# Side work of a 64-step recurrence placed in other thirds of its steps

## The chip, the cores and the metric

The kernel runs on the 8 cores of one Trainium2 chip. Each core computes 4 of the 32 sequences and talks to no other core. The metric is the device time of the slowest core in microseconds, as the median of the runs of a measurement.

## The reference

`reference(x, ctx, mask, weights)` takes `x` and `ctx` of 32 sequences x 64 steps x 128 features. Eight residual blocks follow each other, and every one but the seventh reads a layer norm of `x` as its first input:

```
x = x + L0_xattn(norm(x), ctx)   # 16-head attention over 64 keys
x = x + L0_ffn(norm(x))          # low rank, gelu
x = x + L1_xattn(norm(x), ctx)   # an LSTM of 64 steps; each step attends over ctx
x = x + L1_ffn(norm(x))          # 8 experts, the best one, and a shared one
x = x + L2_xattn(norm(x), ctx)   # mLSTM, 4 heads: running sum and maximum of gates
x = x + L2_ffn(norm(x))          # quantised linear, convolution over time, silu, linear
x = x + L3_xattn(ctx, ctx, norm(x))  # 16 heads, 5 sampled keys and values per query
x = x + L3_ffn(norm(x))          # 8 experts, the best two, and a shared one
```

In the third block the attention output of step t-1 is an input of the gates of step t:

```
gates = W_x xn[t] + W_a attn[t-1] + W_h h + b
c, h  = cell(gates, c)
attn[t] = tanh(W_out [softmax(q(h) . ctx) ctx, h] + b_out)
```

The other blocks mostly go over all steps at once, so their work for early steps can run while the recurrence is at later steps.

## The kernel before, in words

Everything is held transposed: 128 features on the partitions, 4 sequences x 64 steps = 256 columns. The engines TensorE (PE), VectorE (DVE), ScalarE (ACT) and GpSimd (POOL) each have one written order of instructions and wait for each other on counting semaphores.

**Three parts.** First the first attention block and feed-forward block run for steps 0 to 15 alone. Then come the 64 steps of the recurrence, `for t in range(T)`. Then the rest of the blocks for all steps that are not done yet. The diff touches what lies beside the recurrence, and that alone.

**One step** is a chain through three engines. PE adds the product with the last attention output to the gates (L814) and begins the next step's gates (L800, L802). ACT takes tanh (L875), DVE forms the cell (L859 to L861), ACT takes tanh of it (L877), DVE forms the hidden state (L864). PE multiplies it with the keys (L825), DVE takes the maximum (L866), ACT the exponentials (L879), DVE transposes them (L868), PE sums (L838) and multiplies with the values (L845), ACT takes tanh (L882), and DVE transposes the result (L871), which the next L814 waits for.

**Thirds.** Into this chain each engine puts side work at three places, by calling `meanwhile(3 * t)`, `meanwhile(3 * t + 1)` and `meanwhile(3 * t + 2)`. Third 0 lies, on PE, ahead of L825, where PE waits for the hidden state; on DVE behind L864. Third 1 lies on PE ahead of L838, where PE waits for the exponentials; on DVE ahead of L871. Third 2 lies at the end, on PE between L845 and the next step's L814, on DVE between L871 and the next L859. A place is written as (step, third) here, or as its number 3 x step + third. A stream of side work is a generator which yields the number of the place before each piece (`in_thirds`).

**The timetable.** `units_early` gives the places of the first attention and the first feed-forward block for steps 16 to 31 (part 1) and 32 to 63 (part 2); attention is done in rounds h of 16 steps, and rounds 2 and 3 make part 2. `A1_PLACES` and `A1_COPIES` give the places where PE projects keys, queries and values for the rounds 2 and 3 in six pieces (L293, 32 small matmuls each) and where DVE copies each piece out of bank 6 (L376). `prepare_tensor` and `prepare_vector` hold preparations for the sampled attention: `d7_pre_tensor` (L1678) multiplies the context with the key weights and then with the value weights, half the sequences at a time; `d7_pre_vector` (L1684) adds the bias; `b6_weights` (L1519 to L1523) rounds two weight matrices. `units_beside` gives the places of the fourth to sixth block for steps 0 to 32, from place 99 on: `norm4`, the experts `mix4`, `norm5`, the mLSTM `lstm5`, the norm of its heads `heads5`, `norm6`, `ffn6`, `norm7`.

**Norms beside the recurrence** (`lnc_...`). PE centres (L197), ACT squares (L214), PE averages (L201, key "v"), DVE adds epsilon (L223, key "v"), POOL takes the inverse root by two Newton steps in nine small instructions (L234 to L239), PE spreads it (L209, key 1, behind a wait for POOL), ACT copies (L216), DVE multiplies (L228).

**POOL's order** is written by hand in the block `gpsimd`, and its end is

```
            d7_setup_gpsimd(pool)
            later_gpsimd(pool)
```

where `d7_setup_gpsimd` waits for the keys and then for the values of `d7_pre_vector` and copies each into a table in two instructions (L1714):

```
            for s, (rows, ready) in enumerate(((d7_kr, d7_kr_ready), (d7_vr, d7_vr_ready))):
                pool.wait_ge(ready, 1)
```

and `later_gpsimd` begins with the Newton steps of `norm4`.

**Fills.** Where PE has no side work in a third 0 it runs 4 matmuls on zeros ahead of it (`FILL_BEFORE`), and where it has none in a third 2 it runs 3 behind it (`FILL_AFTER`), L808. Where it has work there are none, unless the place is in the table `SHORT`, which then gives their number.

Of the kernel before, what the change touches and what calls it, by code (L numbers as in the profile page):

```python
# [78 lines left out]
def build(nc, w, mask, out):  # L79
    ctx = ExitStack()  # L80
    with ctx:
# [466 lines left out]
        def units_early():  # L548
# [8 lines left out]
            for part in (1, 2):  # L557
                if part == 2:
                    last = A1_COPIES[-1]
                for h in ROUNDS[part]:  # L560
                    put((2, [("values", h)]), (0, [("scores", h)]), (1, [("max", h, 0)]), (2, [("max", h, 1), ("sub", h, 0)]), (0, [("sub", h, 1)]), (1, [("exp", h), ("copied", h)]), (2, [("sums", h)]),
# [8 lines left out]
        A1_PLACES = (9, 15, 21, 26, 30, 39)  # L570
        A1_COPIES = (10, 16, 22, 26, 34, 40)
# [53 lines left out]
        def early_tensor(pe):  # L625
            u = EARLY
            for part in (1, 2):
                t0, t1 = RANGE_0[part]
                for h in ROUNDS[part]:
                    yield u["values", h]  # L630
                    a1_turn_values(pe, h)
# [9 lines left out]
                for which in (1, 2):  # L641
# [3 lines left out]
                    if which == 1:  # L645
                        yield from f2_tensor(pe, u, part)

# [1241 lines left out]
        def units_beside():  # L1889
# [3 lines left out]
            def put(stage, *groups):  # L1893
# [3 lines left out]
            norm, norm_heads = ((1, (0,)), (2, ("v",)), (2, (1,))), ((2, (0, "v")), (2, (1,)))  # L1897
# [5 lines left out]
                (1, [("pick", 0)]), (2, [("pick", 1), ("pick", 2), ("pick", 3)]), (0, [("pick", 4), ("pick", 5), ("pick", 6), ("bias", 0)]), (1, [("pick", 7), ("causal", 0)]),  # L1903
                (2, [("pick", 8), ("bias", 1), ("exp", 0)]), (0, [("causal", 1)]), (1, [("c", 0), ("exp", 1)]), (2, ["en", ("c", 1)]),
                (0, [("sums", 0), ("sums", 1)]), (1, ("absn", "n")), (2, [("inverse", 0)]), (0, [("inverse", 1)]), (1, ("h",)))
            put("heads5", *norm_heads)
# [37 lines left out]
        for part in (1, 2):  # L1944
            SHORT[EARLY["p", part]] = SHORT[EARLY["out", part]] = 2
            for which in (1, 2):
                SHORT[EARLY["var", part, which]] = SHORT[EARLY["done", part, which]] = 1
        for stage in ("norm4", "norm5", "norm7"):
# [115 lines left out]
        def prepare_tensor(pe):  # L2064
# [3 lines left out]
            for at, which, half in ((92, 0, 0), (93, 0, 1), (95, 1, 0), (96, 1, 1)):  # L2068
# [3 lines left out]
        def prepare_vector(dve):  # L2072
# [14 lines left out]
            yield 95  # L2087
            d7_pre_vector(dve, 0)
            yield 96
            b6_weights(dve, 1, 0)  # L2090
            yield 97
            b6_weights(dve, 1, 1)
            yield 98
            d7_pre_vector(dve, 1)
            yield 100
            b6_weights(dve, 1, 2)
# [92 lines left out]
        def _(pe):  # L2189
# [11 lines left out]
            rest, meanwhile, pending = in_thirds(merged(early_tensor(pe), project_tensor(pe), prepare_tensor(pe)), later_tensor(pe, 0))  # L2201
# [162 lines left out]
```

## Time and profile before

| | us |
|---|---|
| median of 3 runs | 512.03 (510.63 to 513.22) |
| profiled execution | 512.46 |
| its span, slowest core (core 2) | 510.9 |
| spans of all cores | 505.5 to 510.9 |
| PE busy | 402.8 (79%) |
| DVE busy | 275.9 (54%) |
| ACT busy | 165.6 (32%) |
| POOL busy | 57.4 (11%) |
| mean granted PE clock, core 2 | 0.810 |

A span goes from the first instruction of a core to its last. The granted clock is the share of full speed that TensorE was given; where it is 0.50 the engine runs at 1.2 GHz, where it is 1.00 at 2.4 GHz. In the views below a timeline row is: start, duration, engine, line, operation, what is written <- what is read, shapes, count, and in brackets the idle time before it with what ended it.

### The profile page before, as it was taken

The page shows a single profiled execution, that of the slowest core. Times are in us where ns is not written, and L with a number is a line of the kernel's source. Part 1 is how long each engine was busy: PE and PEld are TensorE (multiplying, and loading weights), DVE is VectorE, ACT ScalarE, POOL GpSimd, SP SyncE. Part 2 cuts the span into 40 slices and gives each one's busy share as a digit, 9 for nine tenths or more (in the row PEclk, how much of TensorE's full clock was granted, in tenths as well). Part 3 has the DMA queues.
Part 4 walks back from the last instruction along what each step waited for, and adds up shares of the span by engine and source line. Part 5 has one row for each costly group of instructions (what it writes and reads, how often), then busy time and mean ns, then how long its engine had stood idle before and what let it go on. Part 6 is the DMA issues. An engine that isn't in the chain of part 4 may idle for free.

```text
span 510.9 us, 18284 instructions; the slowest of 8 cores (505.5 to 510.9 us)
## 1 busy us (share of the span) xinstructions
PE 402.8 (79%) x7787; PEld 267.6 (52%) x7787; DVE 275.9 (54%) x1066; ACT 165.6 (32%) x587; POOL 57.4 (11%) x183
## 2 busy tenths in 40 slices
PE   3567978898788888799989888877797646767697
PEld 2455455554445454566665544435676534444475
DVE  2312555556665656667754655664363474474454
ACT  2034343322443332333332322433133432443011
POOL 1630014131111024200020011000000000000000
PEclk9995697857999897989985777995696556777699
DMA  7100233333320000000000000000000000000000
GB/s 230 60 4 1 82 115 109 90 91 96 92 65 3 1 3 4 3 2 3 4 3 3 3 3 1 3 4 0 2 1 1 2 1 0 1 3 2 0 1 11
DMA packets 3825, 14.04 MB, mean 27 GB/s; under 512 B 544, under 2 KB 672, under 8 KB 3488
## 3 DMA queue, kind: packets, MB, share of 16 engines
q1 hardware_dynamic: 3744, 12.87, 8.6%
q8 instruction: 62, 1.02, 0.8%
q14 instruction: 19, 0.16, 0.1%
HBM read 12.73 MB, written 0.13 MB: 25 GB/s over the span
## 4 chain that ended last, share of the span: by engine, by line
PE 49%; DVE 26%; ACT 15%; issue 8%; DMA 2%; POOL 0%; SPq 0%; POOLq 0%; DVEq 0%
PE ps L808 6%; PE ps L814 5%; PE ps L825 4%; PE ps L845 4%; ACT l_p L879 4%; PE ps L293 3%; PE ps L988 3%; DVE l_pt L868 3%; PE ps L997 2%; DVE l_uv L859 2%; ACT l_tt L875 2%; PE ps L975 2%; DVE l_ct L861 2%; DVE l_tt L860 2%; ACT l_tc L877 2%
## 5 line engine op out<-in xcount | busy, mean ns | idle before, releaser
L808 PE MATMUL ps<-l_fill 128*128 128x384 bf16 x229 | 61.2, 389 | 1.8 <-DVE m_l L1244 1.3
L879 ACT ACTIVATE l_p<-ps,l_nmax 128x65 f32<-128x65 f32 x64 | 20.3, 317 | 53.7 <-DVE l_nmax L866 53.5
L825 PE MATMUL ps<-l_cq,l_hm 128*4 128x64 f32 x512 | 20.7, 239 | 20.1 <-DVE l_hm L864 19.7
L859 DVE SCALAR_TENSOR_TENSOR l_uv<-l_tt 128x64 f32<-128x64 f32 x64 | 15.0, 234 | 38.0 <-ACT l_tt L875 37.8
L808 PEld LDWEIGHTS ps<-l_fill 128*128 128x128 bf16 x229 | 21.4, 110 | 22.8 <-issue 15.2
L882 ACT ACTIVATE l_y<-ps,l_rcp 128x32 f32<-128x32 f32 x64 | 18.4, 288 | 41.6 <-PE ps L845 39.9
L875 ACT ACTIVATE l_tt<-ps 128x96 f32<-128x96 f32 x64 | 16.1, 251 | 48.5 <-PE ps L814 48.0
L800 PE MATMUL ps<-pack_lstm,xn 128*4 128x128 f32 x512 | 30.2, 314 | 1.2 <-DVE xn L182 1.2
L814 PE MATMUL ps<-pack_lstm,l_attn 128*4 128x128 f32 x504 | 28.8, 306 | 2.5 <-DVE l_attn L871 1.5
L830 PE MATMUL ps<-pack_lstm,l_hm 128*32 128x128 f32 x512 | 30.4, 312 | 0.3 <-issue 0.3
L835 PE MATMUL ps<-pack_lstm,l_hm 128*4 128x128 f32 x504 | 29.2, 307 | 0.0
L867 DVE TENSOR_TENSOR l_ch<-l_cw,ps 128x256 f32<-128x256 f32 x64 | 27.0, 422 | 4.1 <-PE ps L830 4.1
L877 ACT ACTIVATE l_tc<-l_ct 128x4 f32<-128x4 f32 x64 | 13.1, 205 | 45.2 <-DVE l_ct L861 45.2
L866 DVE TENSOR_REDUCE l_nmax<-ps 128x1 f32<-128x65 f32 x64 | 14.4, 225 | 23.0 <-PE ps L825 22.4
L871 DVE STREAM_TRANSPOSE l_attn<-l_y 128x32 f32<-128x32 f32 x64 | 13.5, 211 | 21.4 <-ACT l_y L882 20.6
L177 DVE RECIPROCAL ln_r<-ln_r 128x124 f32<-128x124 f32 (+3 forms) x9 | 9.3, 1031 | 28.4 <-ACT ln_r L174 28.4
L845 PE MATMUL ps<-l_ch,l_pt 128*4 128x32 f32 x1024 | 20.6, 201 | 4.9 <-DVE l_pt L868 0.4
L234 POOL TENSOR_SCALAR lnc_y<-lnc_v 64x2 int32<-64x2 int32 (+3 forms) x9 | 1.7, 188 | 199.0 <-DVE lnc_v L223 199.0
L838 PE MATMUL ps<-l_sum,pack_lstm 128*4 128x1 f32 x512 | 13.8, 165 | 11.3 <-ACT l_p L879 11.2
L825 PEld LDWEIGHTS ps<-l_cq,l_hm 128*4 128x4 f32 x512 | 7.0, 84 | 29.2 <-DVE l_hm L864 28.5
L838 PEld LDWEIGHTS ps<-l_sum,pack_lstm 128*4 128x4 f32 x512 | 7.3, 85 | 27.8 <-ACT l_p L879 25.7
L1076 ACT ACTIVATE mx_th<-ps 128x248 f32<-128x248 f32 (+1 forms) x18 | 8.8, 487 | 39.8 <-PE ps L988 39.5
(377 smaller groups left out, 882.5 us busy)
## 6 DMA issues: line engine op xcount, KB each, us to landing
pack_moe<-in_moe SPq DMA_DIRECT2D x16, 433.0 KB, 3.7
pack_lstm<-in_lstm SPq DMA_DIRECT2D x1, 1634.5 KB, 13.6
pack_attn<-in_attn SPq DMA_DIRECT2D x1, 1048.5 KB, 8.5
pack_mid<-in_mid SPq DMA_DIRECT2D x2, 485.5 KB, 3.5
pack_mid<-in_mid SPq DMA_DIRECT2D x2, 485.0 KB, 3.7
pack_first<-in_first SPq DMA_DIRECT2D x1, 448.0 KB, 3.9
pack_ffn<-in_ffn SPq DMA_DIRECT2D x1, 402.5 KB, 9.3
out_x<-pack_first SPq DMA_DIRECT2D x1, 128.0 KB, 1.8
```

What stands on the lines that cost most here:

```text
L800: nc.tensor.matmul(g[32 * j:32 * j + B], xn[:, t:TOK:T], w_x[:, j, :], start=True, stop=False)
L808: nc.tensor.matmul(ps[:, SC, 128:128 + FILL], l_fill16[:, 0:128], l_fill16[:, 0:FILL], start=True, stop=True)
L814: mm = nc.tensor.matmul(g[32 * j:32 * j + B], l_attn[:, t - 1, 0:B], w_a[:, j, :], start=False, stop=True)
L825: mm = nc.tensor.matmul(score[32 * j:32 * j + B, 0:T], l_hm[:, cut(j, B)], l_cq[:, cut(j, T)], start=False, stop=True)
L830: mm = nc.tensor.matmul(hpart[t % 2][32 * b:32 * b + 32], l_h[:, b:b + 1].broadcast_to([128, 32]), v["wout_h"], start=True, stop=True)
L835: nc.tensor.matmul(g[32 * j:32 * j + B], l_h, w_h[:, j, :], start=False, stop=False)
L845: mm = nc.tensor.matmul(ctxt[t % 2][32 * j:32 * j + B], l_pt[:, 32 * k:32 * k + B], l_ch[:, k, cut(j, 32)], start=k == 0, stop=k == 1)
L859: nc.vector.scalar_tensor_tensor(l_uv[:, :, :], l_tt[:, 0:2, :], 1.0, l_tt[:, 2:5:2, :], ALU.add, ALU.mult).wait_op(l_tanh_ready, t + 1, G ...
L867: nc.vector.tensor_tensor(l_ch[:, :, :], l_cw[:, :, :], spread(hpart[t % 2], 1, 2), ALU.add).wait_op(l_hp_ready, t + 1, GE).then_inc(l_ch_ ...
L875: nc.scalar.activation(l_tt[:, 0:3, :].rearrange("p a b -> p (a b)"), gates_of(t)[:, 0:96], ACT.Tanh, scale=0.5).wait_op(l_gates_ready, t ...
L877: nc.scalar.activation(l_tc[:, :], l_ct[:, 0:B], ACT.Tanh, scale=0.5).wait_op(l_ct_ready, t + 1, GE).then_inc(l_tc_ready, 1)
L879: nc.scalar.activation(l_p[:, :], score, ACT.Exp, bias=l_nmax[:, :], accum_out=l_sum[:, :]).wait_op(l_max_ready, t + 1, GE).then_inc(l_exp ...
```

## The change

No instruction of the blocks is added or taken away but fills. Places move:

- On PE the transposes of round 2's values go from place 41 = (13,2) to place 36 = (12,0), behind the last product of the feed-forward block. The places of the fifth and sixth projection go from 30 and 39 to 29 and 32, those of their copies from 34 and 40 to 29 and 32.
- In the mLSTM the nine picks (L1387, L1391) leave the places with third 1: 0 goes from 148 to 149, 3 from 149 to 150, 6 from 150 to 152, 7 from 151 to 152, 8 from 152 to 153. The second reciprocal goes from 159 to 158, beside the first; the product behind it from 160 to 159. The norm of the heads centres at 160 and no longer at 161.
- The key products go from 92 and 93 to 93 and 96, the value products from 95 and 96 to 99 and 102. DVE adds the bias of the keys at 97 and not at 95, that of the values at 103 and not at 98. Three of the weight roundings move by one place.
- `SHORT` loses the two fills at place 36 and gains one fill each at 161 and 164.
- PE's later stream is merged with the early ones by place, and no longer chained behind them.

```diff
             for part in (1, 2):
-                if part == 2:
-                    last = A1_COPIES[-1]
                 for h in ROUNDS[part]:
-                    put((2, [("values", h)]), (0, [("scores", h)]), ...
+                    if h != ROUNDS[2].start:
+                        put((2, [("values", h)]))
+                    put((0, [("scores", h)]), ...
-        A1_PLACES = (9, 15, 21, 26, 30, 39)
-        A1_COPIES = (10, 16, 22, 26, 34, 40)
+        A1_PLACES = (9, 15, 21, 26, 29, 32)
+        A1_COPIES = (10, 16, 22, 26, 29, 32)
...
                     if which == 1:
                         yield from f2_tensor(pe, u, part)
+                        if part == 1:
+                            a1_turn_values(pe, ROUNDS[2].start)
...
-                (1, [("pick", 0)]), (2, [("pick", 1), ("pick", 2), ("pick", 3)]), (0, [("pick", 4), ("pick", 5), ("pick", 6), ("bias", 0)]), (1, [("pick", 7), ("causal", 0)]),
-                (2, [("pick", 8), ("bias", 1), ("exp", 0)]), (0, [("causal", 1)]), (1, [("c", 0), ("exp", 1)]), (2, ["en", ("c", 1)]),
-                (0, [("sums", 0), ("sums", 1)]), (1, ("absn", "n")), (2, [("inverse", 0)]), (0, [("inverse", 1)]), (1, ("h",)))
-            put("heads5", *norm_heads)
+                (2, [("pick", 0), ("pick", 1), ("pick", 2)]), (0, [("pick", 3), ("pick", 4), ("pick", 5), ("bias", 0)]), (1, [("causal", 0)]),
+                (2, [("pick", 6), ("pick", 7), ("bias", 1), ("exp", 0)]), (0, [("pick", 8), ("causal", 1)]), (1, [("c", 0), ("exp", 1)]), (2, ["en", ("c", 1)]),
+                (0, [("sums", 0), ("sums", 1)]), (1, ("absn", "n")), (2, [("inverse", 0), ("inverse", 1)]), (0, ("h",)))
+            put("heads5", *norm)
...
-            SHORT[EARLY["p", part]] = SHORT[EARLY["out", part]] = 2
+            SHORT[EARLY["p", part]] = SHORT[EARLY["out", 2]] = 2
-        for stage in ("norm4", "norm5", "norm7"):
+        for stage in ("norm4", "norm5", "heads5", "norm7"):
...
-            for at, which, half in ((92, 0, 0), (93, 0, 1), (95, 1, 0), (96, 1, 1)):
+            for at, which, half in ((93, 0, 0), (96, 0, 1), (99, 1, 0), (102, 1, 1)):
...
-            yield 95
-            d7_pre_vector(dve, 0)
             yield 96
             b6_weights(dve, 1, 0)
             yield 97
+            d7_pre_vector(dve, 0)
+            yield 98
             b6_weights(dve, 1, 1)
-            yield 98
+            yield 101
+            b6_weights(dve, 1, 2)
+            yield 103
             d7_pre_vector(dve, 1)
-            yield 100
-            b6_weights(dve, 1, 2)
...
-            rest, meanwhile, pending = in_thirds(merged(early_tensor(pe), project_tensor(pe), prepare_tensor(pe)), later_tensor(pe, 0))
+            rest, meanwhile, pending = in_thirds(merged(early_tensor(pe), project_tensor(pe), prepare_tensor(pe), later_tensor(pe, 0)))
```

## Rows read from the trace of the kernel before

**Rows 1.** The head of the page: span of the slowest core.
```profile
span 510.9 us, 18284 instructions; the slowest of 8 cores (505.5 to 510.9 us)
```

**Rows 2.** Windows of core 2: span, busy us per engine (count), PE clock, DMA.
```profile
53.30:346.00 292.70, 250.82 (x5631) 154.21 (x5630) 178.02 (x790) 100.27 (x458) 40.59 (x141) 0.86 0.12 34
```

**Rows 3.** The same view cut at the end of each step's L871, nine stretches.
```profile
109.54:114.31 4.77, 4.65 (x141) 3.24 (x140) 2.42 (x12) 1.24 (x6) 3.39 (x15) 0.50 0.36 96
114.31:120.56 6.25, 5.62 (x112) 3.15 (x112) 2.95 (x14) 1.45 (x7) 2.68 (x8) 0.50 0.24 71
...
191.35:197.93 6.58, 6.44 (x100) 3.84 (x99) 3.09 (x15) 1.50 (x7) 3.62 (x6) 0.58 0.02 5
...
280.46:285.40 4.94, 4.62 (x84) 3.24 (x83) 2.74 (x14) 1.48 (x7) 0.00 (x0) 0.68 0.01 3
285.40:290.52 5.12, 4.96 (x80) 2.25 (x79) 3.07 (x14) 1.65 (x9) 0.00 (x0) 0.65 0.00 0
...
299.05:305.23 6.18, 5.45 (x97) 2.99 (x96) 2.23 (x11) 1.61 (x8) 1.78 (x9) 0.52 0.00 1
305.23:310.23 5.00, 4.70 (x80) 2.90 (x81) 2.79 (x14) 1.70 (x8) 0.25 (x2) 0.50 0.02 3
310.23:315.58 5.35, 4.91 (x84) 2.47 (x82) 2.40 (x11) 1.51 (x7) 1.48 (x8) 0.75 0.01 3
...
319.90:324.17 4.27, 3.66 (x83) 2.28 (x82) 2.89 (x14) 1.51 (x7) 0.00 (x0) 1.00 0.01 4
```

**Rows 4.** Timeline of POOL, 203 to 211 us: value table, then norm4.
```profile
203.46 1.77 POOL L1714 TENSOR_SCALAR d_kvb<-shared 64x256 f32<-64x256 f32 x2 [2.41 <-DVE shared L1684]
207.35 0.19 POOL L234 TENSOR_SCALAR lnc_y<-lnc_v 66x2 int32<-66x2 int32 x1 [2.13 <-DVE lnc_v L223]
...
210.11 0.19 POOL L239 TENSOR_TENSOR lnc_y<-lnc_t,lnc_y 66x2 f32<-66x2 f32 x1
```

**Rows 5.** Timeline of DVE and PE, 202 to 212 us.
```profile
202.65 0.65 DVE L1684 TENSOR_TENSOR shared<-ps,pack_mid 128x512 f32<-128x512 f32 x1
...
210.52 0.17 DVE L869 RECIPROCAL l_rcp<-ps 128x1 f32<-128x1 f32 x1
210.78 0.63 PE L209 MATMUL ps<-pack_first,lnc_y 66*128 66x66 f32 x4
```

**Rows 6.** Timeline of PE and DVE, 190 to 194 us.
```profile
190.68 1.11 PE L209 MATMUL ps<-pack_first,lnc_y 64*128 64x64 f32 x4
191.73 1.12 PE L1678 MATMUL ps<-pack_mid,pack_first 128*64 128x128 f32 x8
192.13 0.29 DVE L228 TENSOR_TENSOR xn<-ps,ln_r 128x128 f32<-128x128 f32 x1 [0.78 <-ACT ln_r L216]
...
193.21 0.61 PE L814 MATMUL ps<-pack_lstm,l_attn 128*4 128x128 f32 x8
```

**Rows 7.** Timeline of PE and DVE, 89 to 115 us.
```profile
89.83 1.08 PE L293 MATMUL ps<-xn,pack_attn 128*32 128x32 f32 x64
...
90.97 0.42 DVE L376 TENSOR_TENSOR shared<-ps,pack_attn 128x256 f32<-128x256 f32 x1 [0.38 <-PE ps L293]
...
105.13 0.82 PE L808 MATMUL ps<-l_fill 128*128 128x384 bf16 x2
...
114.63 0.69 PE L338 MATMUL ps<-pack_first,shared 128*128 128x128 f32 x2
```

**Rows 8.** Timeline of PE, DVE and ACT, 283 to 301 us.
```profile
283.71 0.69 PE L1387 MATMUL ps<-l_nm,pack_mid 4*128 4x66 f32 x2
...
286.53 1.46 PE L808 MATMUL ps<-l_fill 128*128 128x384 bf16 x4
...
294.71 0.52 DVE L1446 RECIPROCAL l_n<-l_n 128x66 f32<-128x66 f32 x1
...
295.59 0.23 DVE L859 SCALAR_TENSOR_TENSOR l_uv<-l_tt 128x64 f32<-128x64 f32 x1 [0.36 <-ACT l_tt L875]
...
299.15 0.28 ACT L214 ACTIVATE ln_q<-ps 128x132 f32<-128x132 f32 x1 [0.35 <-PE ps L197]
...
300.09 0.60 PE L814 MATMUL ps<-pack_lstm,l_attn 128*4 128x128 f32 x8
```

More of the change, by code:

```diff
@@ L557, in units_early @@
             for part in (1, 2):
-                if part == 2:
-                    last = A1_COPIES[-1]
                 for h in ROUNDS[part]:
-                    put((2, [("values", h)]), (0, [("scores", h)]), (1, [("max", h, 0)]), (2, [("max", h, 1), ("sub", h, 0)]), (0, [("sub", h, 1)]), (1, [("exp", h), ("copied", h)]), (2, [("sums", h)]),
+                    if h != ROUNDS[2].start:
+                        put((2, [("values", h)]))
+                    put((0, [("scores", h)]), (1, [("max", h, 0)]), (2, [("max", h, 1), ("sub", h, 0)]), (0, [("sub", h, 1)]), (1, [("exp", h), ("copied", h)]), (2, [("sums", h)]),
                         (0, [("inverse", h)]), (2, [("turn", h)]), (0, [("attend", h)]))
@@ L629, in early_tensor @@
                 for h in ROUNDS[part]:
-                    yield u["values", h]
-                    a1_turn_values(pe, h)
+                    if h != ROUNDS[2].start:
+                        yield u["values", h]
+                        a1_turn_values(pe, h)
                     yield u["scores", h]
@@ L1895, in put @@
                 u[stage], last = placed(last, *groups)
-            norm, norm_heads = ((1, (0,)), (2, ("v",)), (2, (1,))), ((2, (0, "v")), (2, (1,)))
+            norm = (1, (0,)), (2, ("v",)), (2, (1,))
             put("norm4", *norm)
```

## The prediction

> **What bounds the kernel now.** I read the spans and clocks of the cores first, then the windows by part, then the windows by step, and at last the timelines of the steps that stand out. Of the span of 510.9 us [rows 1] the recurrence takes 292.70 us [rows 2]; the diff touches nothing before or behind it. The windows cut at the end of each step's L871 show what a step costs: an ordinary one takes 4.27 us with the clock at 1.00 [rows 3], though PE is busy 3.66 us of it. The step is a chain of latencies, and side work in it is free as long as it fits its third. So I price each edit by the stretch in which it lies, against 4.27 us. The stretch called t here goes from the end of step t-1's L871 to the end of step t's; the work of place (t-1,2) therefore lies in stretch t. Rows 3 hold the stretches 13, 14, 31, 50, 51, 54, 55, 56 and an ordinary one. Nearly all long ones have a granted clock near 0.50, the lower of its two levels (1.2 GHz).
>
> **Values and projections, steps 9 to 14.** The projection at (8,2) took 1.08 us and its copy 0.42 us, and the copy waited for PE [rows 7]. The two moved pairs now do this at (9,2) and (10,2), each beside another DVE instruction of the feed-forward block, and three fills go there. Bounds: a gain of 0.3 us where slow fills were in the way, a loss of 0.3 us for each copy that pushes L859; I take 0. At (12,0) two fills (0.82 us) go and two transposes (0.69 us) come [rows 7]: -0.1 us. At (13,0) a projection of 1.08 us goes and four fills come; four took 1.46 us at the low clock [rows 8], and stretch 13 is at 0.50 [rows 3]. The difference is 0.38: +0.4 us, or 0 if the clock is up. At (13,2) the transposes stood between L209 and the next L814, at 114.63, in a stretch of 6.25 us: -0.7 us, their whole 0.69. Sum: -0.4 us; bounds -2.0 (the clock comes back a step or two earlier) and +0.8 (both copies show, the clock falls earlier).
>
> **Key and value products, steps 30 to 33.** Stretch 31 takes 6.58 us [rows 3]. L209 ends at 191.79, the first key product runs 191.73 to 192.85, fills follow, L814 starts at 193.21 [rows 6]. With the product gone, L814 still has to wait for L228, which ends at 192.42 and which the code makes PE wait for ahead of step 31. About 192.5: -0.7 us. A core with a quick L209 gains nearly nothing here, which is the other bound. Then the second product, the bias and the roundings are spread: the bias of 0.65 us [rows 5] no longer sits in a third 2 of stretches 32 and 33, but sits ahead of L871 in step 32. I take -0.2 us, bounds -0.5 and +0.3. In the third 0 of the steps 33 and 34 a product stands for four fills, and PE waits there: 0.
>
> **The wait that is added.** This is the term that decides. The bias of the values moves from (32,2) to (34,1). POOL's order is not changed: it waits for the values, copies them (1.77 us), and only then begins the Newton steps of `norm4`, which took from 207.35 to 210.30 [rows 4]. PE spreads their result at (34,2), and did so at 210.78, 0.5 us after POOL was done [rows 4, 5]. Now DVE starts the bias after L869 of step 34, at 210.6. It takes 0.65 us [rows 5] and ends at 211.3. POOL begins 0.16 us later (203.30 to 203.46 in rows 5 and 4), at 211.4, is done with the table at 213.2, begins the Newton steps at 213.3 and ends them 2.95 us later, at 216.3. PE sits until then with the next step's L814 queued behind L209; ACT's L216 and DVE's L228 of the norm, and behind them the next tanh and L859, wait with it. L209 goes from 210.8 to 216.3: +5.5 us. No cover is left, for nothing else of the recurrence may pass on PE. The rounding that now lies ahead of L223 at (33,2) costs nothing more, as POOL is late anyway. Bounds from rows: 4.7 us (only the table and the Newton steps, 1.77 and 2.95) and 5.9 (the two table copies slowed by 0.2 us each).
>
> PE stands idle for those 5.5 us, and I expect its clock to fall as it did around the short stall before 299.15, where the stretch has 0.52 [rows 8, 3]. L209 takes 1.11 instead of 0.63 us at the low clock [rows 5, 6], the fill and the gates behind it are slower too, and `mix4` begins in step 35 with large matmuls. A step at the low clock with no stall is 0.5 to 0.9 us longer (stretches 13, 51, 55 against 4.27 [rows 3]). For two steps and L209 I take +1.4 us, bounds 0.5 and 2.6. Sum of steps 30 to 36: -0.9 + 5.5 + 1.4 = +6.0 us.
>
> The Trainium skill ("PSUM — Partial Sum Buffer", section "Engine vs sequencer instructions") says that the queues of ScalarE, VectorE and GpSimd are strictly first in, first out. In rows 4 POOL idles 2.13 us for L223 with nothing behind it that was ready, so the trace does not put the rule to the test. By the rule the wait costs what is worked out above; if POOL could take the norm ahead of the table, the change would save about 4.2 us and come out near 507.8.
>
> **Picks, reciprocals and the heads' norm, steps 49 to 56.** At (50,1) the pick of 0.69 us at 283.71 stood ahead of L838 in a stretch of 4.94 us [rows 8, 3]: -0.4 us. The two picks that now lie at (50,2) replace L1391, of like length: 0. At (51,0) four slow fills of 1.46 us, in a stretch of 5.12 us, give way to one pick pair: -0.5 us. But the clock that came back there may come back later: +0.3 us, bounds 0 and 1.0. Both reciprocals now lie at (52,2): the first began at 294.71, two of 0.52 us end at 295.75 or a little later, and L859 began at 295.59 [rows 8]: +0.2 us. At (53,2) PE no longer waits for ACT's square: L871 had ended at 299.05, L214 began at 299.15, L814 at 300.09 [rows 8], about 0.8 us later than in an ordinary step; the rest of the 6.18 us is the low clock with four slow fills at (54,0). With the centring at (53,1) the stretch should be like an ordinary one: -1.9 us, and at least -1.0. The stretches 55 and 56 (5.00 and 5.35 us) were slow by the same fall of the clock: -0.6 us together, bounds 0 and -1.8. Sum: -0.4 - 0.5 + 0.3 + 0.2 - 1.9 - 0.6 = -2.9 us; bounds -4.3 and -1.6.
>
> The moves of PE's merge, the place of the scores of round 2 (42 as before) and DMA issues: 0, the last because no DMA is moved and SyncE's queue is paced by L871.
>
> **Total.** -0.4 + 6.0 - 2.9 = +2.7 us. The profiled execution took 512.46 us, 1.56 us more than its span, and would take 515.2; it lay 0.43 us above the median. Against the median of 512.03 the forecast is 514.7 us.
>
> **Rivals.**
>
> Gains come in full, nearly no change. The same stall, but the clock comes up earlier in steps 13 to 15 and stays up from 52 to 56, and the stall costs little clock: -2.0 + 5.1 - 4.3 = -1.2 us, or 510.8 at its end, 512 in its middle. For it: the low clock makes up most of the excess in rows 3. Against: each place that gives a matmul for fills, as (51,0), works the other way. Chance 0.25.
>
> The stall doesn't land: faster. One mechanism, at (34,2): if POOL is done with the Newton steps before PE asks for them, only the gains are left, -0.4 - 0.9 - 2.9 = -4.2 us, 507.8. It decides once POOL's chain ends 5.5 us earlier than I have it, which needs the bias of the values two thirds sooner or another order on POOL. Nothing in the diff or in rows 4 speaks for it. Chance 0.10.
>
> The clock stays down. Lost fills at (9,2), (10,2), (12,0), (51,0) and the long idle time pull it down for more steps: +0.8 + 7.6 - 1.6 = +6.8 us, 518.8. For it: one slow step costs 0.5 us or more. Against: it always came back within a few steps. Chance 0.13.
>
> The Trainium skill ("TensorE: Matmul & The Clock Gate", section "HAM oscillation — how this bites in real kernels") says that a gap in TensorE's work makes it start slow again. Stretch 54 with its 0.52 behind a stall agrees. With it the stall costs the 1.4 us on top; without it the total would be 513.3.
>
> **Numbers.** Forecast 0.52, with its own range 512.9 to 516.8. A change under 0.5%, that is 2.56 us, cannot be told from none. Slower by more than that (over 514.6): 0.40 of the forecast's 0.52 and the 0.13 of the last rival, 0.53. Within: 0.12 and 0.22 of the first rival, 0.34. Faster (under 509.5): 0.10 and 0.03, 0.13. The range of 8 in 10 is 510.6 to 518.0; it leaves out the faster rival and the upper part of the slowest one.
>
> **What would show it.** Right: in the changed trace L234 of `norm4` starts at once behind L1714 and no longer waits for L223, L209 of step 34 is released by POOL's L239 after an idle time of PE of 5 us or more, and stretch 35 takes 10 us or more with a lowered clock. Stretch 14 is shorter by 0.7 us, stretch 31 by 0.7, stretch 50 by 0.4, stretch 54 by 1 to 1.9; stretch 53 is longer by 0.2. Wrong: stretch 35 stays below 6 us, or the gains of 49 to 56 are below 1.5 or above 4.3 us.

## The result, and the profile after

The changed kernel took 515.5 us in the median of its runs (514.42 to 517.64), the kernel before 512.03 (510.63 to 513.22). The ratio is 1.0081 with a 95% interval of 1.0060 to 1.0102: slower, by a good half of a per cent to one per cent. The forecast was 514.7 us. The profiled execution took 515.02 us.

First the head of the page of the changed kernel, to be read beside [rows 1]. In this kernel every line number above some 650 is 3 higher than before: L1684 is now L1687, L871 is L874, L814 is L817.

```profile
span 513.5 us, 18271 instructions; the slowest of 8 cores (509.7 to 513.5 us)
PE 394.7 (77%) x7780; PEld 264.3 (51%) x7780; DVE 276.8 (54%) x1066; ACT 165.4 (32%) x587; POOL 57.3 (11%) x183
```

The span grew by 2.6 us on the slowest core. It grew by more on the others: the mean of the eight spans went from 508.2 to 512.2 us. Core 2, from which the rows of before were read, was the slowest there.

Now the windows of core 2 of the changed kernel, the recurrence from the end of step 0 on [rows 2] and then cut at the end of each step's L874 [rows 3]: from and to in us, the length, busy time of each engine with its count, the granted clock of TensorE, DMA share, GB/s. The lines are the stretches 13, 14, 31, 35, 36, 50 to 56.

```profile
54.21:348.23 294.02, 241.22 (x5623) 149.35 (x5623) 179.53 (x790) 100.08 (x458) 40.52 (x141) 0.89 0.12 34
...
109.33:114.59 5.26, 5.14 (x82) 2.72 (x81) 2.09 (x11) 1.24 (x6) 3.88 (x16) 0.55 0.31 87
114.59:120.34 5.75, 3.83 (x109) 2.19 (x108) 3.69 (x13) 1.45 (x7) 2.19 (x7) 0.75 0.27 77
190.80:196.68 5.88, 4.34 (x84) 2.34 (x84) 3.94 (x15) 1.50 (x7) 3.71 (x6) 0.65 0.02 6
210.18:221.95 11.77, 6.06 (x87) 4.09 (x87) 3.25 (x17) 1.99 (x9) 3.41 (x11) 0.62 0.01 1
221.95:228.65 6.70, 6.70 (x92) 4.69 (x91) 3.55 (x17) 1.63 (x7) 0.00 (x0) 0.64 0.00 0
285.24:289.67 4.43, 3.69 (x83) 2.76 (x83) 2.83 (x12) 1.49 (x7) 0.00 (x0) 0.83 0.02 4
289.67:294.71 5.04, 4.81 (x80) 2.69 (x79) 3.18 (x13) 1.55 (x9) 0.00 (x0) 0.50 0.00 0
294.71:299.71 5.00, 4.87 (x109) 2.71 (x107) 3.01 (x14) 1.65 (x8) 0.00 (x0) 0.63 0.01 3
299.71:304.06 4.35, 3.68 (x83) 2.19 (x83) 3.21 (x14) 1.52 (x7) 0.00 (x0) 1.00 0.01 4
304.06:308.33 4.27, 3.43 (x93) 1.95 (x93) 2.20 (x12) 1.44 (x7) 1.78 (x9) 1.00 0.00 2
308.33:312.59 4.26, 3.45 (x82) 2.13 (x81) 2.87 (x13) 1.47 (x8) 0.36 (x2) 0.94 0.01 4
312.59:317.96 5.37, 4.93 (x84) 2.48 (x82) 2.41 (x11) 1.51 (x7) 1.36 (x8) 0.73 0.01 3
```

Two lines catch the eye. Stretch 35 takes 11.77 us with PE busy for 6.06 of them; in no other of these stretches does PE stand for so long. Before, it was an almost ordinary step (core 2, the same view):

```profile
211.43:215.77 4.34, 3.02 (x81) 2.01 (x81) 3.25 (x17) 1.99 (x9) 0.00 (x0) 1.00 0.02 4
```

Stretch 54, 6.18 us before [rows 3], is now an ordinary step. Note also the mean clock of the first line, 0.89 against 0.86 in [rows 2]: a kernel can be granted more clock and take longer.

Because one core can mislead, here is the same cut as a mean over the eight cores, worked out from the ends of L871 or L874 on every core (us):

| steps | before | after | difference |
|---|---|---|---|
| 1 to 15 | 70.63 | 70.45 | -0.2 |
| 16 to 29 | 61.55 | 61.27 | -0.3 |
| 30 to 36 | 34.32 | 42.26 | +7.9 |
| 37 to 48 | 52.84 | 52.21 | -0.6 |
| 49 to 58 | 48.90 | 45.52 | -3.4 |
| 59 to 63 | 21.75 | 21.84 | +0.1 |

The sum is +3.6 us. Another 0.5 us lies ahead of the end of step 0 (53.23 and 53.76 us in the mean), where the diff touches nothing. One place loses 7.9 us and another gives back 3.4. Within steps 30 to 36 the means are -0.34 us in stretch 31, +0.07 in 32, -0.16 in 33, +7.42 in 35 and +0.87 in 36; the stretches 30 and 34 stay within 0.1.

The place that loses, in the timeline of core 2 (start, duration, engine, line, output and inputs; in brackets the idle time before, and what ended it):

```profile
206.19 0.15 DVE L223 TENSOR_SCALAR lnc_v<-ps 66x2 f32<-66x2 f32 x1
...
209.27 0.17 DVE L872 RECIPROCAL l_rcp<-ps 128x1 f32<-128x1 f32 x1
209.35 0.67 DVE L1687 TENSOR_TENSOR shared<-ps,pack_mid 128x512 f32<-128x512 f32 x1
210.18 1.77 POOL L1717 TENSOR_SCALAR d_kvb<-shared 64x256 f32<-64x256 f32 x2 [6.56 <-DVE shared L1687]
212.16 0.19 POOL L234 TENSOR_SCALAR lnc_y<-lnc_v 66x2 int32<-66x2 int32 x1 [0.22 <-POOL d_kvb L1717]
214.89 0.19 POOL L239 TENSOR_TENSOR lnc_y<-lnc_t,lnc_y 66x2 f32<-66x2 f32 x1
215.23 1.09 PE L209 MATMUL ps<-pack_first,lnc_y 66*128 66x66 f32 x4 [5.67 <-POOL lnc_y L239]
216.36 0.27 ACT L216 COPY ln_r<-ps 128x132 f32<-128x132 f32 x1 [6.43 <-PE ps L209]
216.57 0.61 PE L817 MATMUL ps<-pack_lstm,l_attn 128*4 128x128 f32 x8
```

This is [rows 4, 5] again with the bias five thirds later, at 103 and not at 98. POOL now idles 6.56 us, not for the variance (L223) but for the bias; the Newton steps follow 0.22 us behind the table; PE stands 5.67 us before L209, and the recurrence's own L817 stands behind L209. The bracket of L216 (6.43 us) is the same wait seen one engine further on, and is not added to it.

The chain of waits goes through just these instructions (start, duration, what; "issue" is time in which the engine waited for nothing that the profile shows):

```profile
209.43 0.60 DVE shared L1687
...
210.18 0.84 POOL d_kvb L1717
211.02 0.08 issue
211.10 0.86 POOL d_kvb L1717
...
212.16 0.20 POOL lnc_y L234
...
214.89 0.20 POOL lnc_y L239
215.10 0.14 issue
215.23 1.09 PE ps L209 x4
```

### The profile page after: what moved, and what is told of

It is laid out like the page before. It is cut to its first block, busy times and chain, and to the rows that moved or that the text cites. A ratio compares the mean times of both kernels' runs of the same rounds, so it can differ in the third digit from the quotient of the medians.

```text
span 513.5 us, 18271 instructions; the slowest of 8 cores (509.7 to 513.5 us)
## 1 busy us (share of the span) xinstructions
PE 394.7 (77%) x7780; PEld 264.3 (51%) x7780; DVE 276.8 (54%) x1066; ACT 165.4 (32%) x587; POOL 57.3 (11%) x183
## 4 chain that ended last, share of the span: by engine, by line
PE 46%; DVE 27%; ACT 15%; issue 8%; DMA 2%; POOL 1%; POOLq 0%; SPq 0%; DVEq 0%
PE ps L817 5%; PE ps L811 4%; PE ps L828 4%; ACT l_p L882 4%; PE ps L848 4%; DVE l_pt L871 3%; PE ps L991 3%; PE ps L293 3%; PE ps L1000 3%; DVE l_uv L862 2%; ACT l_tt L878 2%; PE ps L978 2%; DVE l_nmax L869 2%; DVE l_ct L864 2%; DVE l_tt L863 2%
## 5 line engine op out<-in xcount | busy, mean ns | idle before, releaser
L811 PE MATMUL ps<-l_fill 128*128 128x384 bf16 x222 | 56.6, 374 | 2.4 <-DVE m_l L1247 1.3
L828 PE MATMUL ps<-l_cq,l_hm 128*4 128x64 f32 x512 | 20.1, 233 | 22.9 <-DVE l_hm L867 22.6
L811 PEld LDWEIGHTS ps<-l_fill 128*128 128x128 bf16 x222 | 20.3, 107 | 20.5 <-issue 12.5
L817 PE MATMUL ps<-pack_lstm,l_attn 128*4 128x128 f32 x504 | 28.2, 300 | 3.3 <-DVE l_attn L874 1.5
L803 PE MATMUL ps<-pack_lstm,xn 128*4 128x128 f32 x512 | 29.1, 305 | 1.2 <-DVE xn L182 1.2
L833 PE MATMUL ps<-pack_lstm,l_hm 128*32 128x128 f32 x512 | 29.0, 299 | 0.0
L838 PE MATMUL ps<-pack_lstm,l_hm 128*4 128x128 f32 x504 | 27.9, 295 | 0.0
L880 ACT ACTIVATE l_tc<-l_ct 128x4 f32<-128x4 f32 x64 | 13.1, 205 | 45.6 <-DVE l_ct L864 45.6
L874 DVE STREAM_TRANSPOSE l_attn<-l_y 128x32 f32<-128x32 f32 x64 | 13.5, 211 | 21.8 <-ACT l_y L885 21.2
L828 PEld LDWEIGHTS ps<-l_cq,l_hm 128*4 128x4 f32 x512 | 7.1, 84 | 32.9 <-DVE l_hm L867 32.1
L234 POOL TENSOR_SCALAR lnc_y<-lnc_v 64x2 int32<-64x2 int32 (+3 forms) x9 | 1.7, 187 | 193.6 <-DVE lnc_v L223 193.4
```

Of the source, the lines that this page charges most:

```text
L803: nc.tensor.matmul(g[32 * j:32 * j + B], xn[:, t:TOK:T], w_x[:, j, :], start=True, stop=False)
L811: nc.tensor.matmul(ps[:, SC, 128:128 + FILL], l_fill16[:, 0:128], l_fill16[:, 0:FILL], start=True, stop=True)
L817: mm = nc.tensor.matmul(g[32 * j:32 * j + B], l_attn[:, t - 1, 0:B], w_a[:, j, :], start=False, stop=True)
L828: mm = nc.tensor.matmul(score[32 * j:32 * j + B, 0:T], l_hm[:, cut(j, B)], l_cq[:, cut(j, T)], start=False, stop=True)
L833: mm = nc.tensor.matmul(hpart[t % 2][32 * b:32 * b + 32], l_h[:, b:b + 1].broadcast_to([128, 32]), v["wout_h"], start=True, stop=True)
L838: nc.tensor.matmul(g[32 * j:32 * j + B], l_h, w_h[:, j, :], start=False, stop=False)
```

## The experiments

The theory: the loss is the wait for POOL at (34,2) and the low clock behind it, and what is left of the change gains. The rival: the moved products cost by themselves (their matmuls beside the gates, the bias ahead of L871), and POOL's order matters little. The kernels below change one part each; "with" means on top of the changed kernel, "alone" on top of the kernel before. Each ratio is against the kernel before on the same chip. All were timed in five rounds, but the one with the filled wait in three.

### The norm's Newton steps ahead of the value table

With the whole change, POOL runs the Newton steps of `norm4` between the key table and the value table.

```
-        def d7_setup_gpsimd(pool):
+        def d7_setup_gpsimd(pool, between):
...
+                if s == 1:
+                    pool.wait_ge(d7_table, 2)
+                    between()
+                    pool.wait_ge(ln_std, ln_index(0, 0) + 1)
...
-            lnc_gpsimd(pool, ln_index(0, 0), na)
...
-            d7_setup_gpsimd(pool)
+            d7_setup_gpsimd(pool, lambda: lnc_gpsimd(pool, ln_index(0, 0), B * (RANGE_A[0][1] - RANGE_A[0][0])))
```

> The changed kernel, and on POOL alone the order is turned: the Newton steps of norm4 stand between the table of the keys and the table of the values. The theory is that the changed kernel is slower only because POOL reaches norm4 behind the value table: then stretch 35 falls from 11.77 us to about 4.35 and stretch 36 from 6.7 to 6.2, and the kernel takes 515.5 - 7.9 = 507.6 us (506.5 to 508.7). A rival is that the products and roundings in their new places, or the fills that are gone, cost time and clock by themselves: then stretch 35 falls, but the sum over steps 30 to 36 stays above the 34.3 us of the kernel before, and the time stays at 510 or more.

Measured: 508.17 us, ratio 0.9939 (0.9912 to 0.9966). The order of one engine's queue turns a kernel that is 0.8% slower than before into one that is 0.6% faster, as expected. Timeline of its core 5:

```profile
208.52 0.19 POOL L234 TENSOR_SCALAR lnc_y<-lnc_v 66x2 int32<-66x2 int32 x1 [2.88 <-DVE lnc_v L223]
211.23 0.19 POOL L239 TENSOR_TENSOR lnc_y<-lnc_t,lnc_y 66x2 f32<-66x2 f32 x1
211.37 0.67 DVE L1687 TENSOR_TENSOR shared<-ps,pack_mid 128x512 f32<-128x512 f32 x1
211.56 0.63 PE L209 MATMUL ps<-pack_first,lnc_y 66*128 66x66 f32 x4
212.20 1.77 POOL L1721 TENSOR_SCALAR d_kvb<-shared 64x256 f32<-64x256 f32 x2 [0.79 <-DVE shared L1687]
```

L209 has no bracket: no idle time is shown before it. The bias ends later than L209 begins, which no longer matters, and the table is begun 8 us later than before, measured from the start of stretch 35 (right at it; [rows 4] have it 7.97 us ahead of it), and nothing waits for it there. Windows of the same core, the stretches 35 and 36:

```profile
212.20:216.64 4.44, 3.04 (x81) 2.02 (x81) 3.33 (x17) 1.99 (x9) 1.69 (x2) 1.00 0.02 4
216.64:222.88 6.24, 6.22 (x92) 4.61 (x92) 3.54 (x16) 1.63 (x7) 0.00 (x0) 0.73 0.00 0
```

On the eight cores stretch 35 has a median of 4.45 us (11.77 with the wait, 4.35 before), and steps 30 to 36 take 34.60 us in the mean (42.26 and 34.32). Stretch 36 still has a mean of 6.41 us, against 6.84 with the wait and 5.97 before: its granted clock is 0.54 to 0.73 on seven of the eight cores, with no wait ahead of it.

### The same order of POOL without the change

The kernel before, with nothing but that reordering (the same edit).

> The kernel before with POOL's order turned alone. There the value table was done at 205.23 us and POOL then sat idle for 2.13 us until L223 of norm4, so the order did not matter: by the theory nothing changes, 0 +- 0.5 us, stretch 35 stays at 4.35 us. If turning the order saved time by itself, through the port that POOL and DVE share or otherwise, the gain of the changed kernel with the order turned would not prove that the wait was its loss.

Measured: 511.51 us, ratio 1.0006 (0.9985 to 1.0028). The order is worth nothing by itself, so the last kernel gains by the rest of the change with the wait taken out, and not by the order as such. Timeline of core 2:

```profile
203.18 0.19 POOL L234 TENSOR_SCALAR lnc_y<-lnc_v 66x2 int32<-66x2 int32 x1 [6.25 <-DVE lnc_v L223]
206.33 1.77 POOL L1718 TENSOR_SCALAR d_kvb<-shared 64x256 f32<-64x256 f32 x2 [0.22 <-POOL lnc_y L239]
206.57 0.66 PE L209 MATMUL ps<-pack_first,lnc_y 66*128 66x66 f32 x4
```

POOL now idles 6.25 us for the norm's variance with the bias long done (it had started at 198.64); that idle time costs nobody anything.

### The products alone, and the change without them

The first is the kernel before with the moved products, bias, roundings and PE's merge, the second the changed kernel with products, bias and roundings taken back (PE's merge stays). The core of the first edit:

```
-            for at, which, half in ((92, 0, 0), (93, 0, 1), (95, 1, 0), (96, 1, 1)):
+            for at, which, half in ((93, 0, 0), (96, 0, 1), (99, 1, 0), (102, 1, 1)):
...
-            yield 95
-            d7_pre_vector(dve, 0)
...
+            yield 97
+            d7_pre_vector(dve, 0)
...
-            yield 98
-            d7_pre_vector(dve, 1)
...
+            yield 103
+            d7_pre_vector(dve, 1)
```

> The kernel before, with only the key and value products, their biases and the roundings moved as the change does, and PE's streams merged. By the theory this part carries the whole loss: +7.4 us in stretch 35, +0.9 in 36, -0.6 in 31, together +7.7 us, 519.7 us (518.5 to 521). The rival that the early and late parts share in the loss makes it at most the +3.5 us of the whole change, 515.5.

> The changed kernel with the products, biases and roundings back in the places of the kernel before. By the theory the stall is gone and only the early and late gains are left: 512.0 - 0.2 - 3.4, less some luck of the clock in steps 37 to 48, so 508.2 us (507 to 509.5). It should be slower than the kernel with POOL's order turned by what the spread products save in stretches 31 and 33, 0.3 to 0.8 us. If the loss comes from fills and clock outside step 34, it stays at 511 or more.

Measured: 519.07 us, ratio 1.0139 (1.0110 to 1.0167), and 507.16 us, ratio 0.9923 (0.9896 to 0.9949). The whole loss sits in this part, as expected. What missed is the size of the second. I had expected it behind the kernel with POOL's new order, which keeps the spread products, by 0.3 to 0.8 us; it is not behind, and the intervals overlap. Spreading the products brought nothing that can be measured. The traces say the same: steps 30 to 36 take 34.47 us in the mean without the spread and 34.60 with it and POOL's new order. Windows of the second kernel's cores 5 and 2, stretch 31 with the products where they were:

```profile
188.93:195.50 6.57, 6.43 (x100) 3.83 (x99) 3.07 (x14) 1.50 (x7) 2.76 (x5) 0.60 0.02 5
191.05:197.17 6.12, 5.44 (x97) 3.25 (x97) 3.48 (x14) 1.50 (x7) 3.71 (x6) 0.73 0.02 5
```

Core 5 looks like core 2 before [rows 3], core 2 here does not: the length of this stretch goes with the granted clock (0.60 and 0.73).

Windows of the first kernel's core 2, the stretches 35 and 36:

```profile
208.58:220.28 11.70, 5.71 (x85) 3.93 (x86) 3.17 (x17) 1.99 (x9) 3.41 (x11) 0.71 0.01 1
220.28:225.42 5.14, 4.80 (x92) 3.59 (x92) 3.51 (x16) 1.60 (x7) 0.00 (x0) 1.00 0.00 0
```

The stall is there in full, and on this core the clock had come back before stretch 36. On the seven others that stretch took 6.6 to 7.4 us.

### The wait filled with matmuls

How much of the 7.4 us is the wait, and how much the clock? This kernel has the same wait, but PE computes 26 fills in it, ahead of the wait itself.

```
+            if n == ln_index(0, 0):
+                pe.wait_ge(l_rcp_ready, u[1] // 3 + 1)
+                l_fill(26)
```

> The changed kernel with 26 fills on PE at (34,2), ahead of the wait for POOL's norm4 (each 0.16 to 0.2 us at the upper clock, together about 4.5 to 5 us, so within the 5.67 us that PE was idle). The fills compute nothing that is used. It splits the +7.4 us of stretch 35 into the wait and the clock. By my theory the bare wait is 5.7 us and the rest the low clock behind it: stretch 35 falls from 11.8 to 10.0-10.6 us and stretch 36 from 6.7 to 6.2, L209 takes 0.65 us instead of 1.09, and the kernel gains 1.5 to 2 us, 2 us above the kernel before instead of 3.5. The rival that the stall costs 7.4 us whatever the clock leaves the time and stretch 35 where they are.

Measured: 513.62 us, ratio 1.0055 (1.0027 to 1.0083). Stretch 35 has a median of 10.05 us in place of 11.77. The windows of core 4 (stretches 35 and 36):

```profile
206.88:216.92 10.04, 7.46 (x109) 4.61 (x107) 3.26 (x17) 1.99 (x9) 3.40 (x11) 1.00 0.01 2
216.92:222.06 5.14, 4.79 (x92) 3.59 (x92) 3.51 (x16) 1.60 (x7) 0.00 (x0) 1.00 0.01 3
```

and its timeline of PE (the line numbers are 6 higher than before; L212 is the spreading of the result):

```profile
206.29 4.38 PE L814 MATMUL ps<-l_fill 128*128 128x384 bf16 x26
211.92 0.63 PE L212 MATMUL ps<-pack_first,lnc_y 66*128 66x66 f32 x4 [1.25 <-POOL lnc_y L242]
```

The fills leave an idle time of 1.25 us, the granted clock stays at 1.00 (2.4 GHz), and L212 takes 0.63 us where L209 took 1.09. What is left, 10.05 - 4.35 = 5.70 us, is the wait; the 1.72 us that the fills took away are the clock. The fills compute nothing that is used, and still make that stretch shorter. They did not hold the clock everywhere: on four of the eight cores it is 1.00 in both stretches, on the other four 0.83 to 0.98 in stretch 35 and 0.54 to 0.68 in stretch 36. The kernel is 0.55% above the kernel before, that is 2.8 us where I had expected 2, and its interval overlaps that of the change.

### The late part alone, and its halves

Steps 49 to 56 alone: picks, reciprocals, `h`, the heads' norm and its shortened fills, on top of the kernel before. Then the same with the picks left as before, so that only reciprocals, `h` and norm move.

```
-                (0, [("sums", 0), ("sums", 1)]), (1, ("absn", "n")), (2, [("inverse", 0)]), (0, [("inverse", 1)]), (1, ("h",)))
-            put("heads5", *norm_heads)
+                (0, [("sums", 0), ("sums", 1)]), (1, ("absn", "n")), (2, [("inverse", 0), ("inverse", 1)]), (0, ("h",)))
+            put("heads5", *norm)
...
-        for stage in ("norm4", "norm5", "norm7"):
+        for stage in ("norm4", "norm5", "heads5", "norm7"):
```

> The kernel before with only the picks, the reciprocals, the product behind them and the heads' norm moved, and its two new single fills. The traces say -3.4 us over steps 49 to 58: stretch 54 from 5.9 (mean of the cores) to 4.3, 55 from 4.9 to 4.3, 56 from 5.6 to 4.9, 52 from 4.3 to 5.0. The theory expects 508.6 us (507.5 to 509.7). A rival is that those gains hung on where the clock happened to be after the stall of step 34; then stretches 49 to 51 keep 15.0 us and the gain is 2 us or less, 510 to 511.

> The kernel before with the reciprocals, the product and the heads' norm moved, the picks left where they were. By the theory the stall at (53,2) was the larger part of the late gain: stretch 54 falls to 4.3 us, 55 and 56 by 0.5 each, 53 rises by 0.1: -2.6 us. Stretches 49 to 52 stay at 19.4 us. The rival is that the picks carry the gain by leaving the clock up from step 50 on; then this kernel gains 1 us or less.

Measured: 507.70 us, ratio 0.9936 (0.9908 to 0.9964), and 508.52 us, ratio 0.9947 (0.9923 to 0.9970). The late part alone gains as much as the whole change with the wait taken out (0.9939), and the half without the picks is not to be told from it: steps 49 to 58 take 45.69 and 45.48 us in the mean (48.90 before). That half holds the reciprocals, `h` and the norm together, and no run separates them; but stretch 54, where the centring stood, takes 4.26 or 4.27 us on all eight cores of it. Windows of core 2 of the second kernel, the stretches 51, 52 and 54:

```profile
283.02:288.13 5.11, 4.98 (x80) 2.25 (x79) 3.05 (x13) 1.64 (x9) 0.00 (x0) 0.62 0.00 0
288.13:292.39 4.26, 3.25 (x107) 1.97 (x107) 3.08 (x15) 1.65 (x8) 0.00 (x0) 1.00 0.02 4
...
296.75:301.02 4.27, 3.40 (x93) 1.94 (x93) 2.20 (x12) 1.47 (x7) 1.78 (x9) 1.00 0.01 2
```

In the first kernel the same three stretches of core 2 took 5.04, 5.01 and 4.26 us: with the picks moved, stretch 52 is no longer an ordinary one (4.82 us or more on all eight cores; in the second kernel 4.26 or 4.27 on five of them).

### Are the missing fills to blame for stretch 52?

The moved picks take the place of four fills at (51,0). I held that the clock therefore comes back a step later. The kernel with POOL's new order gets two fills back there.

```
+        SHORT[UNITS[0]["lstm5"]["pick", 8]] = 2
```

> The changed kernel with POOL's order turned, and two fills at (51,0) ahead of the last pick, where the change left none. The theory that the missing fills keep the clock low expects stretch 52 to fall from 4.8-5.0 to 4.3 us, paid by up to 0.7 us in stretch 51: 0 to -0.5 us against the kernel without them. The rival that the fills don't matter there has stretch 52 unchanged and 51 longer: +0.3 to +0.7 us.

Measured: 508.30 us, ratio 0.9954 (0.9924 to 0.9985). Windows of its core 2, the stretches 51 and 52:

```profile
280.37:285.99 5.62, 5.50 (x82) 2.82 (x81) 3.18 (x13) 1.55 (x9) 0.00 (x0) 0.50 0.00 0
285.99:290.93 4.94, 4.61 (x109) 2.67 (x107) 3.03 (x15) 1.65 (x8) 0.00 (x0) 0.69 0.01 3
```

Stretch 51 is 0.6 us longer, with the two fills run at the low level (0.50, that is 1.2 GHz), and stretch 52 has not become ordinary (median 4.97 us; 4.82 without the fills). My reason fell.

### All but the picks, and heads with products

The kernel with POOL's new order and the picks as before, and the kernel before with heads, products and that order of POOL, which has neither the early part nor the picks.

> The changed kernel with POOL's order turned and the nine picks back in the places of the kernel before. The traces so far say that moving the picks only trades time: stretch 50 and 51 shorter by 0.4 us, stretch 52 longer by 0.5. So I expect the same time as with the picks moved, 0.5% or so under the kernel before (-0.3 to +0.3 us between the two), stretches 49 to 58 at 45.5 us. The rival that the picks' places bring the 0.9 us of the forecast makes this kernel 0.9 us slower, 46.6 us over those stretches.

> The kernel before with the heads' part and the products' part of the change and POOL's order turned; values, projections and picks as before. If the early part brings nothing, this is the equal of the full change with POOL's order turned, 2.5 to 3.5 us under the kernel before. If the early part brings the 1 us that its trace shows over steps 0 to 15, this one is 1 us slower than that.

Measured: 509.28 us, ratio 0.9963 (0.9939 to 0.9986), and 510.13 us, ratio 0.9973 (0.9951 to 0.9995). Both times miss what I expected. The first kernel should have equalled the one with the picks moved (0.9939); it lies 1.2 us behind it, with intervals that overlap. The second should have been at least 2.5 us under the kernel before, or a microsecond less if the early part counts; it is 1.3 us under it.

Stretch 52 has medians of 4.81 and 4.47 us though the picks stand as before. So its length does not hang on the picks alone. It goes with stretch 50: over the seven kernels whose picks stand as before, the 23 cores on which stretch 50 took 4.86 to 4.98 us have 4.26 or 4.27 in stretch 52, and the 30 with 4.34 to 4.43 have 4.45 to 5.00. With the picks moved all 48 cores are of the second kind (4.34 to 4.76, then 4.72 to 5.09). What stretch 50 saves, stretch 52 gives back. Steps 49 to 58 take 45.4 to 45.6 us in the three kernels that have the heads' part without the picks, and 45.5 to 45.9 in the six that have both, so the traces show no gain by the picks. By the times it stays open, as the kernels with and without them overlap in every pair.

### The early part alone

The moved values and projections of steps 9 to 14 on top of the kernel before.

```
-        A1_PLACES = (9, 15, 21, 26, 30, 39)
-        A1_COPIES = (10, 16, 22, 26, 34, 40)
+        A1_PLACES = (9, 15, 21, 26, 29, 32)
+        A1_COPIES = (10, 16, 22, 26, 29, 32)
...
+                        if part == 1:
+                            a1_turn_values(pe, ROUNDS[2].start)
```

> The kernel before with only the values' transposes, the projections and their copies moved and the two fills at (12,0) gone. The forecast put this at -0.4 us with bounds of -2.0 and +0.8; the traces say -0.2 us over steps 0 to 15. I expect 0 to -0.5 us against the kernel before, not to be told from none: the transposes leave stretch 14 (6.2 to 5.8 us) and four slow fills take that back in stretch 13. The rival is that the lost fills stretch the time at the low clock over steps 9 to 16, for +1 us or more.

Measured: 510.65 us, ratio 0.9989 (0.9960 to 1.0018): nothing that can be told from no change. The traces of all the kernels together say more. Over steps 1 to 15 the seven kernels with the early part take 69.48 to 70.45 us (mean 70.08), the six without it 70.28 to 71.40 (mean 70.85): 0.8 us less, which is too little for a timing to tell.

This kernel also shows how a place that the edit doesn't touch varies: its steps 49 to 58 took 47.58 us in the mean where the kernel before took 48.90. The stretches 54 to 57 hold 1.1 us of that. For stretch 54, before, five cores took 6.2 us and three 5.3 to 5.4; in this kernel two took 6.2, four 5.3 to 5.4 and two 5.0. The two other kernels with an untouched late part had 48.00 us (POOL's order alone) and 46.15 (products alone, so with the wait 15 steps earlier) over steps 49 to 58.

## Why the prediction was right, and where it wasn't

**The sign and the place.** What was to be seen is there: L234 of `norm4` starts 0.22 us behind the table, L209 is released by L239 after an idle time of 5.67 us, stretch 35 takes 11.77 us with a clock of 0.62, and [rows 4] had told it beforehand, since POOL's queue puts the table ahead of the norm. The Trainium skill ("PSUM — Partial Sum Buffer", section "Engine vs sequencer instructions") calls these queues strictly first in, first out. Here that can be read: on core 2 the norm's variance (L223) was ready at 206.34 us and POOL stood idle until 210.18, and L234 still came behind the table, at 212.16; with the order changed by hand the wait was gone. The rival in which the stall does not land had rested on no row, and did not come.

**The size of the stall.** Wait and clock were put at 5.5 + 1.4 = 6.9 us. Measured against before are 7.42 us in stretch 35 and 0.87 in stretch 36 (means of the cores, 4.35 and 5.97 there), 8.3 together. The wait is 5.70 us by the filled kernel, 0.2 above the forecast. The clock is the mis-sized term: 1.7 us in stretch 35 alone, and in 36 0.9 against the kernel before but only 0.4 against the change with POOL's new order, whose stretch 36 is slow without any wait. That makes 2.1 to 2.6 us, in the upper part of its bounds. I had sized it by L209 and two steps at the low clock, 0.5 to 0.9 us each by [rows 3]. L209 came as worked out (1.09 instead of 0.63 us), but from its end to the end of stretch 35 it took 5.63 us on core 2 and 4.37 on the filled kernel's core 4 with its clock at 1.00: 1.3 us for the first step alone. What was missing is the side work. I had named the large matmuls with which `mix4` begins there and given them no price. In this stretch they no longer fit their third: L1104 took 1.23 us (0.70 on the filled core 4), and L828 began at 219.44, 0.78 us after the hidden state that it needs was ready; on the filled core PE waits 0.24 us for that state. Nor are nearly all long stretches of [rows 3] near 0.50: four of the eight have 0.50 to 0.52, the others 0.58 to 0.75. The fills gave back part of it: steps 30 to 36 took 39.93 us with them, 2.3 less than with the bare wait, and stretch 36 was still at 6.37 us or more on four of the eight cores. The timings of the two kernels, 1.0081 and 1.0055, are too near each other to size the clock by.

**The products.** -0.9 us was forecast. Stretch 31 of core 2 went from 6.58 to 5.88 us, just the 0.7 that was to be seen. But the mean over the cores is -0.34 us, and -0.4 for the stretches 31 to 33 together, and the change without its products is not slower than the change with them and POOL's new order. The step failed in that it read one core. Its bound, the core with a quick L209, was no rarity: before, L209 took 0.65 or 0.66 us on three of the eight cores (stretch 31: 5.77, 5.77 and 6.10 us) and 1.11 or 1.12 on the five others (6.47 to 6.58). In the changed kernel no core is below 5.85 us, so cores with a quick L209 gain nothing here.

**The early part.** -0.4 us was forecast, a gain of 0.7 in stretch 14 less a loss of 0.4 in 13. On core 2 stretch 14 gained 0.5 and 13 lost 0.5; the mean of stretch 14 did not move (6.14 us in both kernels). No timing shows it, alone or in the sum, and 0.4 us is below what a timing can tell. The traces of all kernels put it at 0.8 us, twice the forecast and within its bounds; the sum of 0.7 and 0.4 in the stretches 14 and 13 is not what makes it up, since over the kernels stretch 14 gains 0.2 and 13 loses 0.2, while stretch 11 gains 0.35 and 12 and 15 0.1 each.

**Steps 49 to 56.** -2.9 us were forecast. Measured in the mean are -2.7 in the stretches 50 to 56 and -3.4 in the wider 49 to 58. These compare two profiles. The four kernels with an untouched late part take 46.15 to 48.90 us over steps 49 to 58 (mean 47.7), the nine with the heads' part moved 45.40 to 45.86 (mean 45.6), which makes 2.0 us; the timing of the late part alone, 3.3 us with an interval of 1.8 to 4.7, allows both. Stretch 54 gave 1.9 us on core 2 (6.18 to 4.27) and 1.6 in the mean, as worked out; over the four untouched kernels its mean is 5.58 us and the gain 1.3, for only 11 of their 32 cores take 6.18 or 6.19, each of them one whose stretch 52 was ordinary. Stretch 50 gave 0.5 on core 2 and 0.3 in the mean (0.4 forecast), 53 cost 0.1 (0.2). The step that failed is (51,0): four slow fills for a pick pair were to give 0.5 us, but stretch 51 gave 0.1 (0.15 in the mean). And the return of the clock was to cost 0.3 us in stretch 52; it cost 0.6 (4.38 to 4.96 in the mean), and the reason that I had for it, the missing fills, fell with the kernel that puts two back. The stretches 55 and 56 gave 0.64 and 0.71 us, twice the 0.6 forecast for both, which made up for it. The total of this part is right because these misses cancel, and because core 2 and this profile of the kernel before were among the slow ones at stretch 54. That is luck.

**What lay outside the sum.** The steps 37 to 48 became 0.6 us shorter, which no edit explains. The other kernels have 52.15 to 52.83 us there against 52.84, and the lowest of them is the kernel before with POOL's order turned, whose time is unchanged. So this is no more than the spread between profiles.

**The total.** +2.7 us were forecast, and +2.6 us is what the profile's slowest core shows. The agreement is closer than the terms deserve. The medians differ by 3.5 us and the mean of the cores' spans by 4.0: in the recurrence, steps 30 to 36 lost 1.9 us more than forecast (1.4 by the stall's clock and wait, 0.5 by the products), and 1.0 us came back from step 37 on that was not in the sum. Of the 4.0 us, 0.5 lie ahead of the end of step 0. Rightly chosen was the likeliest case, in which one wait outweighs three small gains, and it decides: without the wait the same change is at 0.9939.

**Better kernels.** Seven of the experiments are faster than both kernels, with intervals below 1. The three fastest are the change without its products at 507.16 us (0.9923), the late part alone at 507.70 us (0.9936), and the whole change with POOL's new order at 508.17 us (0.9939). Their intervals overlap; the simplest of them is the late part alone.

## What to carry to other kernels

When a producer is moved, look not only at who reads its result but at every in-order queue in which the reader stands, and ask what is behind it: the value table could come 8 us later without holding up the recurrence, the norm behind it had 0.5 us [rows 4, 5]. Where a wait must stay, its price is the wait and the clock behind it, here 5.7 and about 2 us. Read a gain of a few tenths on several cores before it enters a sum, and in more than one profile of the kernel before.

## What the runs showed of the hardware that I had not expected

Work that computes nothing used can pay for itself: with 26 fills inside the wait the granted clock stayed at 1.00 through two stretches on four of the eight cores, and stretch 35 was 1.7 us shorter than with the idle wait. The reverse was seen in stretch 51: two fills added while the clock was at 0.50 cost 0.6 us, and the stretch behind them was no shorter for it. The Trainium skill ("TensorE: Matmul & The Clock Gate", section "HAM oscillation — how this bites in real kernels") has a gap in TensorE's work make it start slow again. The filled and the unfilled wait bear that out with 0.83 to 1.00 against 0.51 to 0.62 in the same stretch. A gap is not all there is to it: stretch 36 has 0.54 to 0.73 on seven cores of the change with POOL's new order, where PE has no such wait ahead of it. When the clock comes back differs between cores of the same program: behind the same stretch of 11.7 us one core of the kernel with the products alone had its clock at 1.00 in the next stretch, and the seven others took 6.6 us or more for it.
